# One GPS graph block on one core: gathers further ahead, another order of LayerNorm, expert tiles and edge sums

### Which function is being tuned?

```python
xn = layernorm(x)
agg = segment_sum(edge_weight[:, None] * xn[src], dst, 3125)
gnn = relu(((1 + eps) * xn + agg) @ w1 + b1) @ w2 + b2
q, k, v = heads(xn @ Wq.T + bq), heads(xn @ Wk.T + bk), heads(xn @ Wv.T + bv)   # 8 heads of 32
mix = unheads(q @ (k.T @ v / 3125)) @ Wfc.T + bfc
x = x + gnn + mix
u = layernorm(layernorm(x)) * gamma + beta
w = weights of the top 2 of softmax over (u @ Wr + br)                          # 8 experts
x = x + sum_e w[:, e] * (gelu(u @ W1[e] + b1[e]) @ W2[e] + b2[e])               # 256 -> 512 -> 256
```

### What was edited?

The diff is cut to its core.

- The blocks are 5, 7, 6, 4 and 3 tiles instead of 7, 7, 4, 4 and 3.
- GpSimd's stream has the gathers four rounds ahead of the round instead of two (LEAD), with the same ring.
- The skippable expert tiles stand between the sure ones instead of in one row behind most of them. After the places of a block, four rounds (first block) or one follow before its expert weights are loaded.
- At the start, the edge loads go to ScalarE's DMA queue, VectorE normalises all blocks before the edge steps (but for one), TensorE transposes after the Gram sums of the first three blocks, and the transposed rows are evacuated by ScalarE and VectorE in turn.
- A round's 8 one-hot matmuls form four sums of 2 edge columns in windows of 32 nodes, each in its own quarter of TensorE's columns, instead of two sums of 4 edge columns in windows of 64. VectorE adds four windows for each round.
- In the last part, fetches and adds are spread over the last two blocks' tiles.

```diff
-BLOCKS = (7, 7, 4, 4, 3)
+BLOCKS = (5, 7, 6, 4, 3)
...
-W = 64
+GS = 2
+NS = ET // GS
+W = 32
+RW = 64
 PAIR = 2
+WINS = PAIR * G // GS
 NR = NG // PAIR
 RT = PAIR * G
 RING = 2
 DEEP = 5
-LEAD = 2
+LEAD = 4
 RA = 12
-NWIN = -(-N // W)
+NWIN = -(-(N - W) // RW)
 HEADS = 8
 DK = D // HEADS
 EX, HID = 8, 512
 HC = HID // P
 S4 = 4
 UE = 8
-LAST_TILES = 6
...
-IDS = [list(range(low - LAST_TILES)) + list(range(low, m)) + list(range(low - LAST_TILES, low)) for low, m in zip(MIN_TILES, MT)]
+LAST = [min(6, low * 5 // 8) if c < NCH - 2 else 1 for c, low in enumerate(MIN_TILES)]
+
+
+def tile_order(c):
+
+    low, n = MIN_TILES[c] - LAST[c], MT[c] - MIN_TILES[c]
+    ids = []
+    for i in range(low):
+        ids += [i] + list(range(MIN_TILES[c] + n * i // low, MIN_TILES[c] + n * (i + 1) // low))
+    return ids + list(range(low, MIN_TILES[c]))
...
+IDS = [tile_order(c) for c in range(NCH)]
...
             if c + 2 < NCH:
+                for _ in range(4 if c == 0 else 1):
+                    EARLY.append(fill.pop(0))
                 EARLY += with_weights(c, left) + [("head", c)]
                 left = [("tile", n) for n in range(T0[c], T0[c + 1])]
-                now, turns = len(left) - LAST_TILES, len(fill)
+                now, turns = len(left) - LAST[c], len(fill)
                 for n in range(turns):
                     EARLY.append(fill.pop(0))
                     for _ in range(now * (n + 1) // turns - now * n // turns):
...
-        sure = len(tiles) - LAST_TILES
-        TAIL = [z, y, unit] + with_weights(NCH - 2, over) + [("head", NCH - 2)] + tiles[:2] + [logits] + tiles[2:4] + [ranks] + tiles[4:sure + 1]
-        TAIL += [table] + places(NCH - 1) + with_weights(NCH - 1, tiles[sure + 1:]) + [("head", NCH - 1)]
-        at, fetched = 0, 0
-        for item in list(TAIL):
+        kept = with_weights(NCH - 2, over) + [("head", NCH - 2)]
+        at = [n for n, item in enumerate(kept) if item[0] == "tile"]
+        TAIL = kept[:at[0] + 1] + [z] + kept[at[0] + 1:at[1] + 1] + [y, unit] + kept[at[1] + 1:]
+        TAIL += tiles[:2] + [logits] + tiles[2:4] + [ranks, tiles[4], table] + places(NCH - 1)
+        TAIL += with_weights(NCH - 1, tiles[5:]) + [("head", NCH - 1)]
+        at, fetched, added, weighed = 0, 0, 0, False
+        for item in list(TAIL) + [("tile", n) for n in range(T0[NCH - 1], T0[NCH])]:
             at += 1
-            for _ in range({"z": 2, "route": 2, "tile": 1}.get(item[0], 0)):
-                if fetched < FIRST[NCH - 2] and (item[0] != "tile" or item[1] >= T0[NCH - 2]):
-                    TAIL.insert(at, ("fetch", fetched))
-                    at, fetched = at + 1, fetched + 1
-        added = 0
-        for n in range(T0[NCH - 1], T0[NCH]):
-            TAIL.append(("tile", n))
-            for _ in range(2):
-                if fetched < FIRST[NCH - 1] and fetched < added + FR:
-                    TAIL.append(("fetch", fetched))
-                    fetched += 1
-                if added < fetched - 2:
-                    TAIL.append(("back", added))
-                    added += 1
+            if at > len(TAIL):
+                TAIL.append(item)
+            weighed = weighed or item == table
+            if item[0] in ("z", "route") or item[0] == "tile" and item[1] >= T0[NCH - 2]:
+                last = FIRST[NCH - 1] if item[0] == "tile" and item[1] > T0[NCH - 1] else FIRST[NCH - 2]
+                for _ in range(2):
+                    if weighed and added < fetched - (2 if fetched < last else 0):
+                        TAIL.insert(at, ("back", added))
+                        at, added = at + 1, added + 1
+                    if fetched < last and fetched < added + FR:
+                        TAIL.insert(at, ("fetch", fetched))
+                        at, fetched = at + 1, fetched + 1
...
-                if c == 0:
-                    sp.wait_ge(edge_pad, 1)
-                    for a, v in ((edge_ints[:, 0, :], src), (edge_ints[:, 1, :], dst), (edge_rows[:, 2, :], edge_weight)):
-                        flat_v = v.rearrange("a n -> (a n)")
-                        for g0, g1 in ((0, WHOLE_G), (WHOLE_G, FULL_G)):
-                            sp.dma_start(a[g0:g1, :], flat_v[g0 * GE:g1 * GE].rearrange("(g e) -> g e", e=GE)).then_inc(edges_in, 16)
-                        sp.dma_start(a[FULL_G:FULL_G + 1, 0:LAST_E],
-                                     flat_v[FULL_G * GE:EDGES].rearrange("(g e) -> g e", g=1)).then_inc(edges_in, 16)
-
...
+            act.wait_ge(edge_pad, 1)
+            for a, v in ((edge_ints[:, 1, :], dst), (edge_ints[:, 0, :], src), (edge_rows[:, 2, :], edge_weight)):
+                flat_v = v.rearrange("a n -> (a n)")
+                for g0, g1 in ((0, WHOLE_G), (WHOLE_G, FULL_G)):
+                    act.dma_start(a[g0:g1, :], flat_v[g0 * GE:g1 * GE].rearrange("(g e) -> g e", e=GE)).then_inc(edges_in, 16)
+                act.dma_start(a[FULL_G:FULL_G + 1, 0:LAST_E],
+                              flat_v[FULL_G * GE:EDGES].rearrange("(g e) -> g e", g=1)).then_inc(edges_in, 16)
...
+            def even_pair(n):
 
                 t0, nt = PAIRS[n]
                 act.wait_ge(xnT_psum, n + 1)
-                v = bank[n % 2][:, 0:KC * nt * TP].rearrange("p (c j n) -> p c j n", c=KC, j=nt)
-                act.activation(column_pair(xnT, t0, nt), v, ACT.Copy)
-                act.activation(column_pair(aggT, t0, nt), v, ACT.Identity, scale=eps1[:, 0:1]).then_inc(xnT_ready, 1)
-
-
-            pairs = list(range(len(PAIRS)))
+                act.activation(column_pair(xnT, t0, nt), turned_pair(n), ACT.Copy)
+                act.activation(column_pair(aggT, t0, nt), turned_pair(n), ACT.Identity, scale=eps1[:, 0:1]).then_inc(xnT_even, 1)
...
+            act.wait_ge(dve_done, EPS_STEP)
+            for n in range(0, len(PAIRS), 2):
+                even_pair(n)
...
+            def odd_pair(n):
+
+                t0, nt = PAIRS[n]
+                dve.wait_ge(xnT_psum, n + 1)
+                dve.tensor_copy(column_pair(xnT, t0, nt), turned_pair(n))
+                dve.tensor_scalar(column_pair(aggT, t0, nt), turned_pair(n), eps1[:, 0:1], None, ALU.mult).then_inc(xnT_odd, 1)
+            statistics(0)
+            for c in range(1, NB):
                 statistics(c)
-                if c > 0:
-                    normalise(c - 1)
-                    edges(c - 1)
+                normalise(c - 1)
+                if c == 1:
+                    edges(0)
             normalise(NB - 1)
-            edges(4)
+            for n in range(1, len(PAIRS), 2):
+                if n // 2 < 4:
+                    edges(n // 2 + 1)
+                odd_pair(n)
...
-            for n, (t0, nt) in enumerate(PAIRS):
-                if n in (2, 4, 7, 9):
-                    edges((2, 4, 7, 9).index(n))
+            def normed(b):
+                pe.wait_ge(xn_ready, b + 1)
+                pe.wait_ge(xn_act_ready, b + 1)
+
+            def turn_pair(n):
+
+                t0, nt = PAIRS[n]
                 if n >= 2:
-                    pe.wait_ge(xnT_ready, n - 1)
+                    pe.wait_ge(xnT_odd if n % 2 else xnT_even, n // 2)
+                normed(block_of(t0))
                 for t in range(t0, t0 + nt):
-                    if t == t0:
-                        pe.wait_ge(xn_ready, block_of(t) + 1)
-                        pe.wait_ge(xn_act_ready, block_of(t) + 1)
                     for c in range(KC):
                         o = c * nt * TP + (t - t0) * TP
                         ins = pe.transpose(bank[n % 2][:, o:o + TP], xn[:, t, c * P:(c + 1) * P], ident[0:TP, 0:TP])
                 ins.then_inc(xnT_psum, 1)
-                if t0 < TILE0[EARLY_GRAM]:
-                    gram_tiles(t0, t0 + nt)
+
+            turn_pair(0)
+            turn_pair(1)
+            edges(0)
+            for b in range(EARLY_GRAM):
+                normed(b)
+                gram_tiles(TILE0[b], TILE0[b + 1])
+            edges(1)
+            for n in range(2, len(PAIRS)):
+                turn_pair(n)
+                if n in (3, 5):
+                    edges(n // 2 + 1)
...
-                wait_from(pe, group_added, (n - 1) * PAIR)
+                wait_from(pe, group_added, (n - 1) * WINS)
                 pe.wait_ge(onehot_ready, n + 1)
-                for j in range(G):
-                    for h in range(PAIR):
-                        ins = pe.matmul(bank[6 + b][h * W:(h + 1) * W, 0:D], onehot[:, b * RT + h * G + j, :], msg_at(r * RT + h * G + j),
-                                        start=(j == 0), stop=(j == G - 1))
+                for j in range(GS):
+                    for h in range(WINS):
+                        ins = pe.matmul(bank[6 + b][h * W:(h + 1) * W, 0:D], onehot[:, b * RT + h * GS + j, :], msg_at(r * RT + h * GS + j),
+                                        start=(j == 0), stop=(j == GS - 1))
...
```

(115 more changed lines are left out.)

27 lines of the change are left out of this document (9 added, 18 removed).

### What does the profiler show before the change?

How to read it: one execution, slowest core, us unless ns; L and a number is a source line. 1 busy time by engine, 2 the same in 40 slices (tenths; PEclk the granted TensorE clock), 3 DMA queues, 4 the chain that set the end, 5 groups by cost and what they waited for, 6 DMA issues and landing times.

```text
span 845.8 us, 13055 instructions
## 1 busy us (share of the span) xinstructions
PE 599.4 (71%) x3391; PEld 465.5 (55%) x3391; DVE 355.8 (42%) x1309; ACT 191.4 (23%) x512; POOL 505.2 (60%) x549
## 2 busy tenths in 40 slices
PE   1846677844765069979882997986969677878691
PEld 1734346722452048856671785765846456867580
DVE  5435336522256024453660334563355422343752
ACT  1660110000120013232310223311234132242220
POOL 2057777777777777777777774437776277331202
PEclk9978687966877569999797899989889879979796
DMA  8389838333333378775444996526775068566772
GB/s 212 103 262 393 300 107 301 105 105 107 106 106 105 88 255 266 239 232 177 136 120 126 326 296 211 154 57 183 248 267 158 26 183 252 159 175 196 207 208 86
DMA packets 96013, 155.32 MB, mean 184 GB/s; under 512 B 18509, under 2 KB 60163, under 8 KB 95798
## 3 DMA queue, kind: packets, MB, share of 16 engines
q1 hardware_dynamic: 54774, 75.56, 27.6%
q0 software_dynamic: 28768, 67.57, 27.2%
q10 hardware_dynamic: 12384, 11.15, 3.9%
HBM read 119.09 MB, written 35.08 MB: 182 GB/s over the span
## 4 chain that ended last, share of the span: by engine, by line
POOL 40%; PE 28%; issue 17%; DMA 5%; DVE 5%; ACT 2%; SPq 1%; DVEq 1%; PEldq 1%; POOLq 0%; ACTq 0%; PEld 0%
POOL ring L680 20%; POOL xnT L680 14%; PE bank L1436 11%; PE bank L1448 8%; POOL place_rows L707 5%; PE bank L1304 2%; DMA shared<-in_W 2%; PE bank L1344 1%; PE bank L1212 1%; PE bank L1424 1%; DVE xfTe L1141 1%; DMA place_rows<-shared,backi 1%; DMA xres<-in_x 1%; PE bank L1352 1%; DMA y_rows<-ye 1%
## 5 line engine op out<-in xcount | busy, mean ns | idle before, releaser
L680 POOL DMA_INDIRECT ring<-xn_rows,srct x224 | 212.2, 947 | 128.9 <-issue 67.7
L680 POOL DMA_INDIRECT xnT<-xn_rows,srct x192 | 181.9, 947 | 58.6 <-issue 58.6
L1436 PE MATMUL bank<-xfTe,shared 128*128 128x128 f32 x1104 | 154.8, 300 | 17.8 <-DVE xfTe L1141 12.6
L1436 PEld LDWEIGHTS bank<-xfTe,shared 128*128 128x128 f32 x1104 | 149.5, 214 | 24.7 <-DVE xfTe L1141 16.3
L954 DVE TENSOR_SCALAR onehot<-iotaP,rel,wt 128x64 f32<-128x64 f32 x416 | 99.3, 335 | 139.6 <-PE bank L1304 139.4
L1448 PE MATMUL bank<-w2e,hT 128*128 x552 | 133.2, 384 | 17.1 <-DVE ye L1150 7.8
L846 ACT ACTIVATE hT<-bank,b1T 128x128 f32<-128x128 f32 x340 | 97.2, 368 | 205.1 <-PE bank L1436 180.4
L1448 PEld LDWEIGHTS bank<-w2e,hT 128*128 128x128 f32 x552 | 100.1, 191 | 32.7 <-issue 21.5
L1141 DVE TENSOR_SCALAR xfTe<-bank,gammaT,betaT 128x128 f32<-128x128 f32 x170 | 61.8, 404 | 120.7 <-PE bank L1424 120.1
L1304 PE MATMUL bank<-ring,onehot 128*64 128x256 f32 x448 | 72.4, 479 | 43.6 <-DMA ring<-xn_rows,srct 41.4
L707 POOL DMA_INDIRECT place_rows<-shared,backi x50 | 59.2, 1183 | 70.5 <-DVE backi L1121 56.1
(11 more groups left out here) (167 smaller groups left out, 535.4 us busy)
## 6 DMA issues: line engine op xcount, KB each, us to landing
shared<-in_W SPq DMA_DIRECT2D x69, 512.0 KB, 5.1
ue<-place_rows SPq DMA_DIRECT2D x85, 128.0 KB, 3.8
y_rows<-ye ACTq DMA_DIRECT2D x85, 128.0 KB, 3.8
place_rows<-zeros SPq DMA_DIRECT2D x2, 2688.0 KB, 20.7
w2e<-in_W SPq DMA_DIRECT2D x1, 4096.0 KB, 16.6
place_rows<-zeros SPq DMA_DIRECT2D x2, 1920.0 KB, 22.7
ring<-xn_rows,srct POOLq DMA_INDIRECT x224
xnT<-xn_rows,srct POOLq DMA_INDIRECT x192
```

The costliest lines, as they stand in the source:

```text
L680: pool.indirect_dma_start(out=msg_at(r * RT + j), out_offset=None, in_=xn_rows, in_offset=bass.IndirectOffsetOnAxis(ap=at(j), axis=0)).the ...
L1436: ins = pe.matmul(bank[1 + k % 2][:, m * P:(m + 1) * P], w1s[:, k % S4, c, m * P:(m + 1) * P], xfTe[:, k % 2, c, :], start=(c == 0), stop= ...
```

### How fast was the old version?

| | before |
|---|---|
| median of 3 runs | 844.17 us (839.78 to 847.16) |
| the profiled execution | 847.54 us, span 845.8 us |
| TensorE matmul busy | 599.4 us (71%) |
| GpSimd busy | 505.2 us (60%) |
| VectorE busy | 355.8 us (42%) |
| ScalarE busy | 191.4 us (23%) |
| gathers of xn rows, 416 | 1.25 us apart |
| mean granted TensorE clock | 0.842 |

### What happened to the run time?

The edit cost 1.7% of the run time.

The changed kernel takes 860.0 us (median of 4 runs, 857.76 to 862.02), beside 845.66 us before (839.78 to 848.85). The ratio is 1.0169, with a 95% interval of 1.0118 to 1.0220. The forecast was 823 us, in a range of 802 to 840: wrong side, and 20 us outside the range.

A forecast was written before the change was run, and what follows sets the result against it. GpSimd's gather pace was taken to bound the kernel until about 651 us, then mostly TensorE for some 195 us. 844 - 12 - 11 - 10 - 8 + 15 - 3 = 815, plus 8 us of waits: 823 us, between 802 and 840.

The forecast's parts named there:

- the lead as a gain: GpSimd's scatter waits: gathers four rounds ahead put 20 us of work before each, removing the 10.97 us routing-table wait.
- quarter sums: Edge-sum rounds on TensorE: a round falls from 1.88 to about 1 us, on the path only late, perhaps 8 us gained.
- The frame of the sum: Whole kernel: GpSimd's pace until the last gather at about 651 us, then some 195 us of tiles, routing and write-back.
- The 8 us that the sum set aside: Allowance for part of the gain turning into waits for TensorE: 8 us, taking 815 to 823 us.
- The start: Before the first gather: it comes at about 35 us instead of 47.25, 12 us less.
- The block sizes: Smaller first blocks take some 10 of 19 us of gather waits for TensorE; the larger third block adds 15 us.
- four more sure tiles: Behind the third block's scatters: growing from 4 to 6 node tiles adds 4 sure expert tiles of 3.73 us, 15 us.
- The alternating tiles: Expert tiles: alternating them, together with earlier fetches, is worth perhaps 3 us.
- the earlier fetches: Fetches made earlier: together with alternating tiles, worth perhaps 3 us.
- The sentence about the other side: TensorE already limits from 460 us, so earlier gathers only queue: 858 us; slower by over 1% had chance 0.04.

### Why was the prediction wrong?

**The main cause.** The kernel became slower because gathering four rounds ahead puts a block's scatters behind 16 more gathers in GpSimd's own stream, 20 us, and TensorE has no expert tiles of that block until they land. With only the lead put back to two rounds, the changed kernel took 836.9 us instead of 860.0 (1.1% faster than before instead of 1.7% slower), TensorE's wait for the second block's rows fell from 27.08 to 4.25 us, and the scatters left 2.0 us after their addresses were ready instead of 24.3. With the lead of four as the only change to the kernel before, it took 878.1 us instead of 844.1. The loss starts at the second block: the first block's scatters also left 19 us later, but TensorE, which had few gathered rows to work on there, began its expert work at 261.5 us either way.

**The step that failed: the lead as a gain.** The prediction said that two more rounds before each scatter wait "should take the 10.97 us away", and booked 11 us of gain. It was the wait of GpSimd for the third block's scatter addresses, and it did go. But filling a wait with work is free only if the work ends when the wait would have. Here 20 us of gathers were put before a wait of 11 us for one block, and before the scatters of the first two blocks, where GpSimd had not waited for the addresses at all. The kernel before shows it: the addresses of the first two blocks were ready 8.6 and 4.8 us before their scatters left. So the term was -11 us in the sum and +24 us on the chip. It could have been read from the trace before: two rows per block, address ready and first scatter.

**The second step that failed: quarter sums.** The prediction took a round on TensorE from 1.88 to about 1 us and booked 8 us. The size was right for a dense round (1.04 us), but the part as a whole costs about 10 us: with it undone the kernel took 849.6 us. It doubles the windows into which VectorE adds the sums (208 instead of 104 adds), and VectorE loads each window's position into a register at 0.75 us where nothing hides it. VectorE's stand before the adds grew from 11 to 59.5 us, and TensorE's waits behind it by some 25 us, in three groups of rows of 10, 10 and 6 us. Besides, of the 59 us that the rounds' matmuls got cheaper, 32 came back in TensorE's other matmuls, at a mean granted clock of 0.809 instead of 0.845. Both are measured; their shares in the 10 us aren't. The prediction priced only the rounds on TensorE.

**The frame of the sum** failed too. The prediction let the kernel run at GpSimd's pace until the last gather and added a fixed 195 us behind it. The last gather did leave 13.5 us earlier (636.6 instead of 650.1 us), but TensorE's last round of edge sums began 22 us later (690.8 instead of 668.6), GpSimd waited 55.7 us instead of 20.0 for the fourth block's scatter addresses, and 223 us followed the last gather instead of 196. The 8 us that the sum set aside for waits of this kind were too few.

**The start** was right: 12 us forecast, 11.2 us measured (first gather at 36.07 instead of 47.25 us). How much of it reaches the end was not tried alone.

**The block sizes** were priced at -10 and +15 us, so 5 us against the change. With the old sizes put back the kernel took 874.1 us, so the new ones are worth about 13 us. The 15 us of four more sure tiles were added as if nothing else moved; but the first block's scatters begin at 242 instead of 289 us, in a stretch where TensorE has little to do (busy 24 of the 87 us from 193 to 280), and the third block's scatters come some 29 us earlier (563 against 592 us). Those two are read from the traces; that they make up the 13 us between them is an argument.

**The alternating tiles** (skippable ones between sure ones), booked with the earlier fetches at 3 us of gain, are open: with the skippable tiles in one row the kernel took 866.6 us, but the two intervals overlap. They didn't cost 10 us or more. The fetches were not tried alone.

**The sum again.** The change without its lead and without its quarter sums takes 821.0 us, 23 us less than before. So the other parts as a whole gain 23 us, where the sum without those two terms gives them 2 us (-12, -10, +15, -3 and +8); the two parts undone there had the wrong sign. That 821 lies by the forecast of 823 for the entire change is chance. The sentence about the other side named 858 us, near the measured 860, and one half of its reason came about: gathers queued before TensorE, as the late last round shows. But it gave the lead no cost of its own, nor the quarter sums, and it counted 15 us for the added tiles, whose block sizes gained instead. TensorE fell behind in large part because it had stood 27 us for scattered rows: with the lead of two its last round began at 660.5 instead of 690.8 us. So this number too is near by luck.

### What carries over to other kernels?

An engine that issues both prefetches and scatters from one ordered stream pays for a deeper prefetch with later scatters: before raising the lead, compare for each scatter the time its input is ready with the time it leaves, and let the scatters go first if the gap is already there (here the run with the lead of two did that in part; scatters ahead of all further gathers were not tried). When a change splits work into more and smaller pieces, price the piece's fixed cost on every engine that handles it, the register loads for its address too, and not only on the engine that gets faster. When one engine's work shrinks, compare its total busy time too: here 32 of the 59 us saved in one kind of matmul came back in the others. Wait times that a change fills are worth at most their own length, and only where they stand.

### What did the runs show of the hardware?

- One gather by an index list takes GpSimd 1.25 us and one scatter 1.5 us, back to back, in every run here; so a block's scatters leave only after whatever gathers stand before them. The Trainium skill, PSUM — Partial Sum Buffer, Engine vs sequencer instructions, calls GpSimd's queue strictly first in, first out; the trace agrees, with 24.3 us between addresses and first scatter while GpSimd was gathering.
- A register load of a window's position on VectorE has 304 ns at the median, and with what stands behind it VectorE gets through one in 0.75 us (four in 3.00 us). Behind the one-hots of a round most of it is hidden (0.68 us of stand before the adds at 450.73 us).
- One-hot rows of 32 columns cost VectorE 320 ns, those of 64 columns 335 ns: halving the width saved 4%.
- After TensorE stood idle its matmuls took longer: the two transposes of a tile's rows took 0.66 us after the wait of 27.08 us and 0.38 us in the dense stretch behind it, and the round at 433.22 us took 1.94 us where the one at 446.98 us took 1.04. The granted clock was 0.61 of full speed from 400 to 437 us, with TensorE busy 7.13 us of 37, and 0.95 from 437 to 485 us; with the lead of two it was 0.82 from 400 to 437 us, with 27.09 us busy. From 200 to 250 us in the change it was 0.50, the lower of its two levels (1.2 of 2.4 GHz), with TensorE busy 13.58 us of 50. So a wait for scatters costs a little more than itself.
- The same 1120 matmuls of the first expert layer took 158.4 us in the change, at a mean granted clock of 0.809, and 145.7 us with the edge sums in halves, at 0.845; at a granted clock of 1.00 one took 0.12 us in both.
